# Strips of 32 columns on TensorE in three places of a Mamba-2 and mixture-of-experts layer

## Chip, cores and metric

The kernel runs on 8 cores of one Trainium2 chip (trn2). Each core computes one of eight pieces of 512 tokens (4 sequences of 1024 tokens, two cores for each). The time is the device time in microseconds (us) of the slowest core. A program on all cores is launched once; no core talks to another.

## What is computed

The input x is (4, 1024, 256). The layer gives x + mixer(xn) + experts(xn) with xn the layer norm of x. Cut to what matters here:

```python
# mixer: 32 heads of width 64, 8 groups of 4 heads, state 32, 2048 channels
z, xBC, dt = split((xn @ W_in + b_in) * mup_vector)
xBC = silu(causal_conv4(xBC)); x, B, C = split(xBC)
dt = softplus(dt + dt_bias); a = exp(-dt * exp(A_log))
state[t] = a[t] * state[t-1] + dt[t] * x[t] * B[t]        # per head, 64 x 32
y = state . C + D_param * x
y = y * silu(z)
y = y * rsqrt(mean(y * y over the 256 channels of the group) + 1e-5) * norm_w
mixer = y @ W_out + b_out
# experts: a shared one (704 wide, gated by a sigmoid), eight of width 176, the two likeliest weighted
probs = softmax(xn @ W_router.T); combine = the two largest of probs, else 0
experts = shared * sigmoid(.) + sum over e of combine[:, e] * (silu(xn Wg[e]) * (xn Wu[e])) @ Wd[e]
```

## The kernel before

Everything of a core lies in on-chip memory with channels on the 128 partitions and its 512 tokens along the row. Products of weights are made of 16-bit halves in three TensorE instructions (L570, L571, L572 in `pairs`); the rest are 32-bit products, for each of which the profile holds two records, or 16-bit ones.

**Queues.** Each engine has its own list of instructions in a fixed order, written by hand; semaphores join them. The list MAIN sets one order for all engines in the first part: `feed p` and `prev p` carry the 18 channel blocks (pairs p) of the tokens ahead of the core's own through projection, convolution and state; `own p` does so for the core's tokens; `experts n` does one of 17 blocks of 128 hidden channels. What an engine reaches stands in its way until its waits are met. PSUM has 8 banks: two accumulators (`acc_bank`), three in ring a (gates, conv inputs, transposed x) and three in ring d (up projections, weights `bc`, states, results `wo`).

**Previous tokens.** `prev_step(p)` on TensorE makes the state products of pair p-3 (`prev_states`, L671) and turns the blocks of pair p-2 (L658). Each block of 128 channels holds two heads; a head's state is 32 rows by 64 columns of the bank `prev_state`, a sum over four chunks of 128 tokens. ScalarE applies SiLU (L1035) and copies the turned block to `x_tok`, two buffers (L1041); VectorE does the taps of the convolution (L1499, L1501) and copies history (L1514). `take_state` on VectorE waits for all of them.

**Experts.** For a block n, TensorE projects `gate` and `up`, then lays the routing weights of the block's 128 channels over a bank (L724): 16-bit weights of 9 experts in three parts, so 27 rows (`cmbb`), times a selection of columns. A block that spans several experts gets a 128-column product for its first and one of 32 columns for each part that differs. VectorE multiplies (L1601, L1607), ScalarE and GpSimd split the result in halves (L1080, L1261), TensorE projects down (L570 to L572 with wd). ScalarE copies conv inputs (L1016, L1018).

**Scan.** 32 steps s of `mix` (L820, L826) follow; from step 17 some also project blocks 0 to 7 of z. ScalarE's L1148, VectorE's L1693 and L1704 serve each step.

**Tail.** y is gated by silu(z) in 16 blocks (`gate_y`, L1713); while TensorE projects the blocks 8 to 15 of z (L570 to L572 with late), ScalarE takes them (L1163) and squares y (L1194). The odd blocks 1, 3, 5, 7 are squared on VectorE (L1716). GpSimd adds the two squares of a group (L1336), TensorE sums each group over its channels by four products with one moving column (`square_sum`, L948), with the 128 x 128 squares as weights; VectorE scales (`group_squares`, L1720), GpSimd takes the root for four groups at a time (L1340, kept in `gv`). The result is `times_w_out` (L958), 16 banks' worth in ring d, each added to the total by `add_share` on VectorE (L1737), which waits for the root of its group. Groups 0 to 3 use root 0, groups 4 to 7 root 1. Then the output is stored.

```python
            for n in range(Z_AHEAD, NX - 2):
                gate_input(n)
            square_sum(0)
            square_sum(1)
            gate_input(NX - 2)
            square_sum(2)
            square_sum(3)
            gate_input(NX - 1)
```

## Time and profile before

| what | us |
|---|---|
| median of 3 runs (371.58 to 372.31) | 372.04 |
| the profiled execution, its own time | 374.32 |
| its span on the slowest core (core 1) | 372.5 |
| spans of the eight cores | 365.7 to 372.5 |
| TensorE busy; share of the chain that ended last | 321.5; 51% |
| VectorE busy; share of the chain | 272.6; 21% |
| ScalarE busy | 200.2 |
| GpSimd busy | 124.6 |

The span runs from the first to the last instruction of a core; the profiled execution took 1.8 us more than its longest span, and 2.3 us more than the median. PE is TensorE's matmul, PEld its weight load, DVE VectorE, ACT ScalarE, POOL GpSimd. The length of a PE record includes the way through the array, so records overlap; how long a product holds the engine is read from start to start, or from the chain, whose pieces don't overlap.

### The profile page before, as it was taken

The page shows a single profiled execution, that of the slowest core. Times are in us where ns is not written, and L with a number is a line of the kernel's source. Part 1 is how long each engine was busy: PE and PEld are TensorE (multiplying, and loading weights), DVE is VectorE, ACT ScalarE, POOL GpSimd, SP SyncE. Part 2 cuts the span into 40 slices and gives each one's busy share as a digit, 9 for nine tenths or more (in the row PEclk, how much of TensorE's full clock was granted, in tenths as well). Part 3 has the DMA queues.
Part 4 walks back from the last instruction along what each step waited for, and adds up shares of the span by engine and source line. Part 5 has one row for each costly group of instructions (what it writes and reads, how often), then busy time and mean ns, then how long its engine had stood idle before and what let it go on. Part 6 is the DMA issues. An engine that isn't in the chain of part 4 may idle for free.

```text
span 372.5 us, 6608 instructions; the slowest of 8 cores (365.7 to 372.5 us)
## 1 busy us (share of the span) xinstructions
PE 321.5 (86%) x2565; PEld 209.0 (56%) x2565; DVE 272.6 (73%) x527; ACT 200.2 (54%) x363; POOL 124.6 (33%) x99
## 2 busy tenths in 40 slices
PE   0647959858499996999999799998999999997996
PEld 0517624424165653643444356886878877576985
DVE  2287389889788959979999945769899635983343
ACT  1292191383947793768785644445665567861000
POOL 1155304133532143084335233432445220445200
PEclk9966998998789999899999989998999999998999
DMA  7991520000000000001000055107110010000001
GB/s 191 327 332 71 166 75 0 0 1 2 0 3 0 2 2 1 2 1 57 2 0 0 0 139 202 31 3 255 30 30 15 19 29 0 2 0 0 2 0 56
DMA packets 7934, 19.05 MB, mean 51 GB/s; under 512 B 992, under 2 KB 5600, under 8 KB 7008
## 3 DMA queue, kind: packets, MB, share of 16 engines
q1 hardware_dynamic: 7904, 18.65, 15.8%
q8 instruction: 20, 0.33, 0.4%
q14 instruction: 10, 0.08, 0.1%
HBM read 17.59 MB, written 1.05 MB: 50 GB/s over the span
## 4 chain that ended last, share of the span: by engine, by line
PE 51%; DVE 21%; ACT 4%; issue 4%; POOL 2%; DVEq 0%; ACTq 0%; POOLq 0%
PE bank L958 7%; DVE arena L1501 6%; PE bank L570 6%; PE bank L572 6%; PE bank L571 6%; PE bank L826 5%; PE bank L820 4%; DVE xbc L1713 3%; PE bank L671 3%; PE bank L774 2%; PE bank L782 2%; PE bank L792 2%; DVE late L1501 2%; PE bank L783 2%; DVE hist L1514 1%
## 5 line engine op out<-in xcount | busy, mean ns | idle before, releaser
L1501 DVE SCALAR_TENSOR_TENSOR arena<-arena,parm 128x512 f32<-128x512 f32 x87 | 67.0, 816 | 3.1 <-ACT arena L1018 2.5
L1148 ACT ACTIVATE arena<-bank,da 128x128 f32<-128x128 f32 x128 | 36.5, 371 | 31.9 <-PE bank L783 25.1
L1016 ACT ACTIVATE arena<-bank,ev_bias,ev_scale 128x512 f32<-128x512 f32 x29 | 22.4, 780 | 31.7 <-PE bank L572 18.0
L1704 DVE SCALAR_TENSOR_TENSOR xbc<-xbc,parm,bank 128x128 f32<-128x128 f32 x64 | 19.3, 344 | 20.4 <-PE bank L826 20.1
L958 PE MATMUL bank<-gu_l,xbc 128*128 128x256 f32 x128 | 31.1, 405 | 0.0
L1261 POOL TENSOR_TENSOR arena<-arena 128x512 f16<-128x512 f32 (+1 forms) x9 | 15.3, 1696 | 39.7 <-ACT arena L1080 39.7
L1737 DVE SCALAR_TENSOR_TENSOR wd_l<-bank,gv,wd_l 128x256 f32<-128x256 f32 x32 | 13.9, 479 | 19.9 <-PE bank L958 17.8
L958 PEld LDWEIGHTS bank<-gu_l,xbc 128*128 128x128 f32 x128 | 25.8, 204 | 4.0
L570 PE MATMUL bank<-xh,gu_h 128*128 128x512 f16 (+1 forms) x68 | 26.4, 389 | 1.6 <-DVE arena L1601 1.2
L571 PE MATMUL bank<-xl,gu_h 128*128 128x512 f16 (+1 forms) x68 | 26.4, 388 | 0.0
L572 PE MATMUL bank<-xh,gu_l 128*128 128x512 f16 (+1 forms) x68 | 26.4, 388 | 0.0
L820 PE MATMUL bank<-arena 128*128 128x128 f32 x128 | 21.4, 291 | 1.8 <-DVE arena L1612 1.8
L570 PE MATMUL bank<-late,wx_h 128*128 128x512 f16 (+1 forms) x40 | 16.0, 406 | 7.7 <-DVE wx_l L1397 4.9
L1601 DVE SCALAR_TENSOR_TENSOR arena<-bank,in_scale,arena 128x512 f32<-128x512 f32 (+1 forms) x17 | 12.6, 744 | 13.1 <-issue 5.6
L1693 DVE TENSOR_TENSOR arena<-arena,bank 128x512 f32<-128x512 f32 x32 | 21.7, 681 | 0.6 <-PE bank L774 0.6
L1309 POOL TENSOR_TENSOR arena<-arena 128x512 f32<-128x512 f32 x8 | 11.1, 1386 | 31.6 <-ACT arena L1136 31.6
L826 PE MATMUL bank<-arena 128*64 128x128 f32 x256 | 21.5, 290 | 0.0
L1501 DVE SCALAR_TENSOR_TENSOR late<-late,parm 128x512 f32<-128x512 f32 x27 | 20.0, 741 | 0.0
L820 PEld LDWEIGHTS bank<-arena 128*128 128x128 f32 x128 | 17.9, 196 | 3.7 <-DVE arena L1612 2.2
L1270 POOL TENSOR_TENSOR arena<-sc,cf 128x1024 f32<-128x1024 f32 x8 | 15.2, 1902 | 13.9 <-PE bank L826 13.9
L620 PE MATMUL bank<-xbc 128*128 128x128 bf16 (+1 forms) x110 | 10.5, 256 | 10.6 <-DMA xbc<-w_x 10.5
L1261 POOL TENSOR_TENSOR late<-arena,late 128x512 f16<-128x512 f32 x8 | 12.1, 1522 | 21.8 <-ACT late L1080 21.8
(253 smaller groups left out, 824.3 us busy)
## 6 DMA issues: line engine op xcount, KB each, us to landing
xbc<-w_x SPq DMA_DIRECT2D x4, 640.0 KB, 10.6
xbc<-w_down SPq DMA_DIRECT2D x1, 2176.0 KB, 10.5
arena<-c_rows SPq DMA_DIRECT2D x32, 64.0 KB, 2.1
gu_h<-w_z SPq DMA_DIRECT2D x1, 2048.0 KB, 9.1
gu_l<-w_out SPq DMA_DIRECT2D x1, 2048.0 KB, 8.9
xbc<-w_gu SPq DMA_DIRECT2D x1, 1152.0 KB, 22.1
arena<-x SPq DMA_DIRECT2D x2, 512.0 KB, 9.0
xbc<-w_gu SPq DMA_DIRECT2D x1, 1024.0 KB, 15.1
```

Of the source, the lines that this page charges most:

```text
L570: mm(o, wh, rh, start=start, stop=False)
L571: mm(o, wh, rl, start=False, stop=False)
L572: return mm(o, wl, rh, start=False, stop=stop)
L820: mm(b[:, span(pr)], sbd[:, g, pr * P:(pr + 1) * P], crep[:, g, :], start=pr == 0, stop=False, skip_group_check=True)
L826: last = mm(b[HP * e:HP * (e + 1), span(pr)], xd[:, (4 * g + h) * HP:(4 * g + h + 1) * HP], mb[s % 2][:, span(h)], start=False, stop=True, ...
L958: last = mm(b[:, j * D:(j + 1) * D], xbc[:, n, span(2 * k + j)], wo[:, n, :], start=n == 2 * g, stop=n == 2 * g + 1)
L1016: ins = fn(u[n % RU][:, TAPS - 1:UW], b[:, :], ACT.Identity, bias=ev_bias[:, j:j + 1], scale=ev_scale[:, j:j + 1])
L1148: ins = fn(lb[s % 2][:, span(h)], b[:, span(h)], ACT.Exp, bias=da_own[:, q, 4 * g + h:4 * g + h + 1])
L1261: gp.tensor_tensor(hl[f % DOWN_LAG][0:m, :], hin[f % 2][0:m, :], hh[f % DOWN_LAG][0:m, :], ALU.subtract).then_inc(s_hl.sem, 1)
L1501: ins = v.scalar_tensor_tensor(a, uu[:, j:j + TT], w, a, ALU.mult, ALU.add)
L1693: v.tensor_tensor(mb[s % 2].rearrange("p (h i) -> p h i", h=4), lb[s % 2].rearrange("p (h i) -> p h i", h=4), acc_bank[g // 4][:, span(k)] ...
L1704: ins = v.scalar_tensor_tensor(xx, xx, d_par[:, 2 * g + k:2 * g + k + 1], b[:, span(k)], ALU.mult, ALU.add)
```

## The change

Four edits.

1. `prev_states` now takes a group of four heads (two blocks) at once, and goes over the four chunks outside and the four heads inside: products that follow each other write 32 different partitions each. The products are the same. It waits for both x_tok blocks; ScalarE waits for the earlier group instead of the earlier block.
2. The routing weights of a block are laid down by one product of 96 rows for every block. `cmbb` has 96 rows, zeroed at the start by one GpSimd memset; seven blocks with several experts take a 96 x 128 selection that comes by a new transfer `pick` behind `cb` on the same queue; TensorE waits for both transfers after `small_products`.
3. The sums of squares are made by weights of 32 columns of ones over the squares as 512 moving columns: four groups go to the four strips of 32 partitions of `acc_bank[k]`, first the even blocks, then the odd. The sums stand as rows, so VectorE copies the bank (`take_sum_rows`, L1770 of the changed kernel), TensorE turns it by four transposes (`turn_sums`), and `group_squares` reads one column in 32.
4. The odd squares of blocks 1, 3, 5, 7 go from VectorE to GpSimd, and GpSimd's seven additions go away. In the tail the two sums stand elsewhere among the z blocks.

```diff
+        KB = 3 * H
         sel = {}
         for n in (H, E + 1):
-            sel[n] = cb[0:3 * n, o:o + n]
+            sel[n] = cb[0:KB, o:o + n]
             o += n
-        seltail = cb[0:3 * (E + 1), o:o + P]
+        seltail = cb[0:KB, o:o + P]
         ev_scale = sb("ev_scale", [P, NIN], F32)
...
+        pick = early(len(MIXED) * P // 2).bitcast(BF16)[0:KB, :].rearrange("p (n m) -> p n m", n=len(MIXED))
...
-        cm = carve(G * P).rearrange("p (g i) -> p g i", g=G)
+        cm_flat = carve(G * P)
+        cm = cm_flat.rearrange("p (g i) -> p g i", g=G)
+        sum_rows = [cm_flat[:, k * TT:(k + 1) * TT] for k in range(2)]
...
+            sp.dma_start(pick, picks.bitcast(BF16)).then_inc(s_cb, 16)
...
                     last = nc.tensor.transpose(b[:, span(q)], xs[j % (2 * LAG)][:, span(q)], ident)
                 last.then_inc(s_pbt if j < NB else a_full.sem, 1)
 
-            def prev_states(j):
-
-                if j == NB:
+            def prev_states(g):
+
+                j = NB + 2 * g
+                if g == 0:
                     pe.wait_ge(s_pbw, NB)
                     pe.wait_ge(d_done.sem, d_done.at(before_state))
-                pe.wait_ge(a_done.sem, a_done.at(("pxt", j)))
-                g, first = divmod(2 * (j - NB), 4)
-                for e in range(2):
-                    h = first + e
-                    for q in range(Q):
+                pe.wait_ge(a_done.sem, a_done.at(("pxt", j + 1)))
+                for q in range(Q):
+                    for h in range(4):
+                        e = q * P + h % 2 * HP
                         last = mm(prev_state[S * h:S * (h + 1), g * HP:(g + 1) * HP], prev_bp[q][:, g, h, :],
-                                  x_tok[j % 2][:, q * P + e * HP:q * P + (e + 1) * HP], start=q == 0, stop=q == Q - 1,
+                                  x_tok[(j + h // 2) % 2][:, e:e + HP], start=q == 0, stop=q == Q - 1,
                                   skip_group_check=True)
                 last.then_inc(s_pstate, 1)
 
@@ -682,9 +689,8 @@
                     conv_input(("pu", n), PREV_ORDER[n], 0)
 
             def prev_step(p):
-                for n in pair(p - LAG - 1, NPREV):
-                    if n >= NB:
-                        prev_states(n)
+                if NB <= 2 * (p - LAG - 1) < NPREV:
+                    prev_states(p - LAG - 1 - NB // 2)
                 for n in pair(p - LAG, NPREV):
                     prev_turn(n)
 
...
                     pe.wait_ge(d_done.sem, d_done.at("comb"))
                 b = d_slot(("bc", n))
 
-                def weights_onto(rows, pick):
-                    return mm(b[rows, :], pick, cmbb[0:3 * (E + 1), :], start=True, stop=True, skip_group_check=True)
-
-                parts = PARTS[4 * n:4 * n + 4]
-                if parts[0] > E:
-                    o = 32 * (parts[0] - E - 1)
-                    last = weights_onto(slice(0, m), seltail[:, o:o + m])
+                first = PARTS[4 * n]
+                if n in MIXED:
+                    chosen = pick[:, MIXED.index(n), :]
+                elif first > E:
+                    chosen = seltail[:, 32 * (first - E - 1):32 * (first - E - 1) + m]
                 else:
-                    last = weights_onto(slice(0, P), sel[E + 1][:, parts[0]:parts[0] + 1].broadcast_to([3 * (E + 1), P]))
-                    for j, part in enumerate(parts):
-                        if part == parts[0]:
-                            continue
-                        if part > E:
-                            pick = seltail[:, 32 * (part - E - 1):32 * (part - E)]
-                        else:
-                            pick = sel[E + 1][:, part:part + 1].broadcast_to([3 * (E + 1), 32])
-                        last = weights_onto(slice(32 * j, 32 * j + 32), pick)
-                last.then_inc(d_full.sem, 1)
+                    chosen = sel[E + 1][:, first:first + 1].broadcast_to([KB, P])
+                mm(b[0:m, :], chosen, cmbb[:, :], start=True, stop=True).then_inc(d_full.sem, 1)
 
             def experts_down(n):
                 m = rows_of(n)
...
                     small_products()
-                    pe.wait_ge(s_cb, 16)
+                    pe.wait_ge(s_cb, 2 * 16)
                 if what == "gram":
...
-            def square_sum(g):
-
-                squares = [sz[2 * g]]
-                if g < G - 1:
-                    pe.wait_ge(s_pair.sem, s_pair.at(g))
-                else:
-                    pe.wait_ge(s_sq.sem, s_sq.at(NX - 1))
-                    squares.append(sz[2 * g + 1])
-                if g % GH == 0:
-                    pe.wait_ge(s_m.sem, s_m.at(G * (Q - 1) + g + GH - 1))
+            def square_sums(k):
+
+                pe.wait_ge(s_m.sem, s_m.at(G * (Q - 1) + GH * k + GH - 1))
+                for e in range(2):
+                    if k == 0 and e:
+                        pe.wait_ge(s_odd.sem, s_odd.at(GH - 1))
+                    for g in range(GH * k, GH * (k + 1)):
+                        if k or e == 0:
+                            pe.wait_ge(s_sq.sem, s_sq.at(2 * g + e))
+                        r = S * (g % GH)
+                        last = mm(acc_bank[k][r:r + S, :], one[:, 0:1].broadcast_to([P, S]), sz[2 * g + e], start=e == 0,
+                                  stop=e == 1, skip_group_check=True)
+                last.then_inc(s_rows, 1)
+
+            def turn_sums(k):
+
+                pe.wait_ge(s_taken, k + 1)
                 for q in range(Q):
-                    k = q * GH + g % GH
-                    for part in squares:
-                        last = mm(acc_bank[g // GH][:, k:k + 1], part[:, span(q)], one[:, 0:1], start=part is squares[0],
-                                  stop=part is squares[-1], skip_group_check=True)
-                last.then_inc(s_gs.sem, 1)
+                    last = nc.tensor.transpose(acc_bank[k][:, span(q)], sum_rows[k][:, span(q)], ident)
+                last.then_inc(s_gs, 1)
 
             def times_w_out(g, k):
 
...
                                   stop=n == 2 * g + 1)
                 last.then_inc(d_full.sem, 1)
 
-            for n in range(Z_AHEAD, NX - 2):
+            for n in range(Z_AHEAD, NX):
+                if n == Z_AHEAD + 5:
+                    square_sums(0)
+                if n == Z_AHEAD + 7:
+                    turn_sums(0)
                 gate_input(n)
-            square_sum(0)
-            square_sum(1)
-            gate_input(NX - 2)
-            square_sum(2)
-            square_sum(3)
-            gate_input(NX - 1)
             pe.wait_ge(s_normed, 1)
             for g in range(G):
                 for k in range(2):
                     times_w_out(g, k)
-                for late in {0: [4], 1: [5], 2: [6, 7]}.get(g, []):
-                    square_sum(late)
+                if g == 1:
+                    square_sums(1)
+                if g == 2:
+                    turn_sums(1)
         @block.scalar
         def _(act):
             fn = nc.scalar.activation
...
                 if j - 2 >= NB:
-                    act.wait_ge(s_pstate, j - 2 - NB + 1)
+                    act.wait_ge(s_pstate, (j - NB) // 2)
                 fn(x_tok[j % 2], a_bank[a_full.pos[("pxt", j)] % RA][:, :], ACT.Copy).then_inc(a_done.sem, 1)
...
+            gp.memset(cmbb[:, :], 0.0)
             gp.memset(one[:, :], 1.0).then_inc(s_zero, 1)
...
-            def add_pair(g):
-                if g < GH:
-                    pool.wait_ge(s_odd.sem, s_odd.at(g))
-                    pool.wait_ge(s_sq.sem, s_sq.at(2 * g))
-                else:
-                    pool.wait_ge(s_sq.sem, s_sq.at(2 * g + 1))
-                gp.tensor_tensor(sz[2 * g], sz[2 * g], sz[2 * g + 1], ALU.add).then_inc(s_pair.sem, 1)
-
             def group_roots(k):
                 pool.wait_ge(s_gv.sem, s_gv.at(k))
                 gp.tensor_tensor(gv[:, k, :], gv[:, k, :], half[:, 0:1].broadcast_to([P, Q * GH]), ALU.pow).then_inc(s_pow.sem, 1)
 
-            for g in range(GH):
-                add_pair(g)
+            for n in range(1, Z_AHEAD, 2):
+                pool.wait_ge(s_y.sem, s_y.at(n))
+                gp.tensor_tensor(sz[n], xbc[:, n, :], xbc[:, n, :], ALU.mult).then_inc(s_odd.sem, 1)
             group_roots(0)
-            for g in range(GH, G - 1):
-                add_pair(g)
             group_roots(1)
 
...
                     v.tensor_tensor(xbc[:, n, :], xbc[:, n, :], sz[n], ALU.mult).then_inc(s_y.sem, 1)
-                    if n % 2 and n < Z_AHEAD:
-                        dve.wait_ge(s_y.sem, s_y.at(n))
-                        v.tensor_tensor(sz[n], xbc[:, n, :], xbc[:, n, :], ALU.mult).then_inc(s_odd.sem, 1)
 
             def group_squares(k):
-                dve.wait_ge(s_gs.sem, s_gs.at(GH * k + GH - 1))
-                v.tensor_scalar(gv[:, k, :], acc_bank[k][:, 0:Q * GH], float(G) / DS, EPS, ALU.mult, ALU.add).then_inc(s_gv.sem, 1)
+                dve.wait_ge(s_gs, k + 1)
+                v.tensor_scalar(gv[:, k, :], acc_bank[k][:, :].rearrange("p (n s) -> p n s", s=S)[:, :, 0], float(G) / DS, EPS,
+                                ALU.mult, ALU.add).then_inc(s_gv.sem, 1)
 
             def add_result(k):
 
@@ -1774,10 +1764,20 @@
 
 
 
-            gate_y(range(Z_AHEAD, NX - 2))
+            def take_sum_rows(k):
+
+                dve.wait_ge(s_rows, k + 1)
+                v.tensor_copy(sum_rows[k], acc_bank[k][:, :]).then_inc(s_taken, 1)
+
+            gate_y([Z_AHEAD, Z_AHEAD + 1])
+            take_sum_rows(0)
+            gate_y([Z_AHEAD + 2, Z_AHEAD + 3])
             group_squares(0)
+            gate_y([Z_AHEAD + 4, Z_AHEAD + 5])
             gate_y([NX - 2, NX - 1])
             for g in range(G):
+                if g == GH - 2:
+                    take_sum_rows(1)
                 if g == GH - 1:
                     group_squares(1)
                 for k in range(2):
...
     constb = np.concatenate([np.eye(P), np.where(i[:, None] > i, -32768.0, 0.0)] + sel + [tail], axis=1)
-    constb = np.ascontiguousarray(constb.astype(f).view(np.uint32) >> 16).astype(np.uint16)
+    picks = []
+    for n in MIXED:
+        for part in PARTS[4 * n:4 * n + 4]:
+            at = 32 * (part - E - 1)
+            picks.append(tail[:, at:at + 32] if part > E else np.repeat(sel[1][:, part:part + 1], 32, axis=1))
+    picks = np.concatenate(picks, axis=1)[:3 * H]
+    constb, picks = [np.ascontiguousarray(a.astype(f).view(np.uint32) >> 16).astype(np.uint16) for a in (constb, picks)]
 
```

On TensorE, at the third pair of previous tokens ahead of expert block 5 (bank 7 holds the states; late, cf and cb hold constants and x), before:

```order
L671 MATMUL bank<-out_t,arena 32x64 [waits a_done,d_done,s_pbw]
L671 MATMUL bank<-out_t,arena 32x64 x7
L671 MATMUL bank<-out_t,arena 32x64 [waits a_done]
L671 MATMUL bank<-out_t,arena 32x64 x7
L658 MATMUL bank<-cf,late 128x128 [waits a_done,s_psilu]
```

and with the change:

```order
L678 MATMUL bank<-out_t,arena 32x64 [waits a_done,d_done,s_pbw]
L678 MATMUL bank<-out_t,arena 32x64 x15
L665 MATMUL bank<-cf,late 128x128 [waits a_done,s_psilu]
```

The second wait moved ahead of the first product; the sixteen products stay sixteen.

On TensorE in the tail, from behind the z block 12 (wx_h, wx_l, wd_h and wd_l hold the squares), before, where the first two sums follow z block 13:

```order
L948 MATMUL bank<-one,wx_h 128x1 [waits s_m,s_pair]
L948 MATMUL bank<-one,wx_h 128x1 x3
L948 MATMUL bank<-one,wx_h 128x1 [waits s_pair]
L948 MATMUL bank<-one,wx_h 128x1 x3
L570 MATMUL bank<-xh,late 128x512 [waits a_done]
```

and with the change, where they follow z block 12:

```order
L941 MATMUL bank<-wx_h,one 32x512 [waits s_sq,s_m]
L941 MATMUL bank<-wx_h,one 32x512 [waits s_sq] x2
L941 MATMUL bank<-wx_l,one 32x512 [waits s_sq]
L941 MATMUL bank<-wx_h,one 32x512 [waits s_odd]
L941 MATMUL bank<-wx_h,one 32x512
L941 MATMUL bank<-wx_l,one 32x512 x2
L577 MATMUL bank<-xh,late 128x512 [waits a_done]
```

The sums of groups 0 to 3 now stand in one piece, with a wait for all of GpSimd's squares in its middle, ahead of the z blocks 13 to 15.

On GpSimd in the tail, before:

```order
L1336 TENSOR_TENSOR wx_h<-wx_h 128x512 [waits s_sq,s_odd]
L1336 TENSOR_TENSOR wx_h<-wx_h,wx_l 128x512 [waits s_sq,s_odd]
L1336 TENSOR_TENSOR wx_l<-wx_l 128x512 [waits s_sq,s_odd]
L1340 TENSOR_TENSOR gv<-gv,half 128x16 [waits s_gv]
L1336 TENSOR_TENSOR wx_l<-wx_l 128x512 [waits s_sq]
L1336 TENSOR_TENSOR wd_h<-wd_h 128x512 [waits s_sq] x2
L1340 TENSOR_TENSOR gv<-gv,half 128x16 [waits s_gv]
```

and with the change:

```order
L1337 TENSOR_TENSOR wx_h<-xbc 128x512 [waits s_y,s_cs]
L1337 TENSOR_TENSOR wx_h<-xbc 128x512 [waits s_y]
L1337 TENSOR_TENSOR wx_l<-xbc 128x512 [waits s_y] x2
L1333 TENSOR_TENSOR gv<-gv,half 128x16 [waits s_gv] x2
```

Four squares stand where seven additions stood, and nothing stands between the two roots.

## Rows read from the trace of the kernel before

**Rows 1.** The chain that ended last, previous tokens: start us, us, engine and line.

```profile
102.49 2.21 PE bank L671 x32
...
112.94 1.32 PE bank L671 x32
...
129.19 0.60 PE bank L658 x4
```

**Rows 2.** Timeline of PE in the scan: start, us, what; strips alternating over heads.

```profile
235.66 1.10 PE L807 MATMUL bank<-arena 128*32 128x64 f32 x64
```

**Rows 3.** Timeline of PE: the weights of block 7, of one expert.

```profile
132.42 0.38 PE L572 MATMUL bank<-xh,gu_l 128*128 128x512 f16 x1
132.73 0.38 PE L724 MATMUL bank<-cmbb,cb 27*128 27x512 bf16 x1
133.05 0.39 PE L570 MATMUL bank<-late,wd_h 128*128 128x512 f16 x1
```

**Rows 4.** Timeline of PE: the weights of block 5, where two parts differ.

```profile
108.25 0.70 PE L724 MATMUL bank<-cmbb,cb 27*128 27x512 bf16 x3
108.88 0.39 PE L570 MATMUL bank<-arena,wd_h 128*128 128x512 f16 x1
```

**Rows 5.** Timeline of PE in the scan: products of 128 and of 96 rows.

```profile
229.24 0.22 PE L782 MATMUL bank<-cb 128*128 128x128 bf16 x1
229.30 0.22 PE L783 MATMUL bank<-cumb,cb 96*128 96x128 bf16 x1
229.35 0.22 PE L782 MATMUL bank<-cb 128*128 128x128 bf16 x1
```

**Rows 6.** Timeline of DVE: its waits, in brackets with what ended them.

```profile
109.31 0.75 DVE L1601 SCALAR_TENSOR_TENSOR arena<-bank,in_scale,arena 128x512 f32<-128x512 f32 x1 [1.66 <-PE bank L724]
...
117.91 0.75 DVE L1601 SCALAR_TENSOR_TENSOR arena<-bank,in_scale,arena 128x512 f32<-128x512 f32 x1 [1.11 <-PE bank L572]
...
166.01 5.58 DVE L1501 SCALAR_TENSOR_TENSOR arena<-arena,parm 128x512 f32<-128x512 f32 x7 [2.52 <-ACT arena L1018]
...
183.59 0.75 DVE L1501 SCALAR_TENSOR_TENSOR arena<-arena,parm 128x512 f32<-128x512 f32 x1 [0.56 <-ACT late L1018]
```

**Rows 7.** Timeline of PE: what follows two waits.

```profile
99.78 0.58 PE L570 MATMUL bank<-arena,wd_h 128*128 128x512 f16 x1 [5.27 <-DVE arena L1553]
100.16 0.63 PE L571 MATMUL bank<-arena,wd_h 128*128 128x512 f16 x1
...
147.69 0.39 PE L570 MATMUL bank<-xh,wx_h 128*128 128x512 f16 x1 [2.87 <-ACT out_t L1041]
```

**Rows 8.** Timeline of PE in the tail: first piece of z block 8, then results and a sum.

```profile
317.23 0.39 PE L570 MATMUL bank<-xh,late 128*128 128x512 f16 x1
...
331.64 3.62 PE L958 MATMUL bank<-gu_l,xbc 128*128 128x256 f32 x16
337.67 1.05 PE L948 MATMUL bank<-one,wx_l 128*128 128x1 f32 x8 [2.42 <-POOL wx_l L1336]
338.59 5.39 PE L958 MATMUL bank<-gu_l,xbc 128*128 128x256 f32 x16
...
350.75 18.35 PE L958 MATMUL bank<-gu_l,xbc 128*128 128x256 f32 x80
```

**Rows 9.** Windows: stretch, us, busy us (count) by engine, granted PE clock, DMA.

```profile
340.00:344.00 4.00, 4.00 (x14) 3.23 (x12) 0.87 (x2) 0.00 (x0) 0.07 (x1) 0.57 0.00 0
```

**Rows 10.** Timeline of DVE: the first gating, beside GpSimd additions, the last.

```profile
316.60 1.29 DVE L1713 TENSOR_TENSOR xbc<-xbc,wx_h 128x512 f32<-128x512 f32 x2 [0.51 <-ACT wx_h L1160]
...
323.88 3.43 DVE L1713 TENSOR_TENSOR xbc<-xbc,wx_l 128x512 f32<-128x512 f32 x2
...
332.94 1.42 DVE L1713 TENSOR_TENSOR xbc<-xbc,wd_l 128x512 f32<-128x512 f32 x2
```

**Rows 11.** Timeline of POOL: two additions beside DVE, and a root.

```profile
321.56 3.52 POOL L1336 TENSOR_TENSOR wx_h<-wx_h 128x512 f32<-128x512 f32 x2 [16.00 <-ACT wx_h L1194]
...
333.10 3.29 POOL L1340 TENSOR_TENSOR gv<-gv,half 128x16 f32<-128x16 f32 x1 [3.72 <-DVE gv L1720]
```

16 lines of the change are left out of this document (9 added, 7 removed).

## The prediction

> **What bounds it now.** I read the page first, then the chain of waits, then the timelines of the engines around the changed lines. TensorE holds 51% of the chain and VectorE 21%, as the page says, so a cut on TensorE is worth its full size only where VectorE also waits. From 102.5 to 129.8 us the chain is TensorE alone, the state strips among it [rows 1]; yet VectorE waits only 1.66 and 1.11 us there [rows 6]. Between 166 and 184 us it waits 2.52 and 0.56 us for conv inputs that come from TensorE through ScalarE [rows 6]; behind that it is the bound up to 212 us. The scan isn't touched. In the tail TensorE bounds again: 128 records of the last product, with a wait of 2.42 us for GpSimd's additions, which themselves stood behind the root of 3.29 us [rows 8, 11].
>
> **Edit 1, state strips.** A pair's 32 records take 1.32 us now and 2.21 us on the lower clock [rows 1]. The scan's states are the same product (128 rows, 32 columns of weights, 64 moving) with the heads in turn: 64 records in 1.10 us [rows 2], so 0.55 us for 32, and 1.1 on the lower clock. The edit saves 0.8 us a pair, eight times, and 1.1 where the clock is low. The wait for the second block comes first now; ScalarE copies both blocks one step earlier, so it costs nothing; if ScalarE were late, up to one copy, 0.6 us a pair.
>
> **Edit 2, routing weights.** A one-expert block takes 133.05 - 132.42 = 0.63 us from the product ahead of it to the one behind [rows 3]. A 96-row product stands between 128-row ones without a gap, 0.11 us for two of 128 columns [rows 5]; two of 512 columns are 0.44. So each block saves 0.19 us, and the seven mixed ones 0.31 more, as L724 takes 0.63 there and 0.32 alone [rows 3, 4]: 0.5 each, 5.4 us of TensorE in all. The transfer `pick`, 172 KB, and the memset fall at the start, 10 us and more before their readers; they cost nothing. If `pick` came late, the first expert block would wait for it: up to 1 us.
>
> **What of both reaches the end.** *102 to 130 us:* TensorE saves 1.1 + 3 x 0.8 + 2 x 0.5 = 4.5 us. VectorE can take only its two waits, 2.8 us; then it is the bound. Bounds: 1.1 (one wait closes) and 4.5 (all passes, as ScalarE's next piece waits for TensorE's transposes). I take 2.8, the row of the engine that comes next. *130 to 147 us:* a chain over ScalarE, GpSimd and VectorE; TensorE runs ahead and waits longer than the 2.87 us of before [rows 7]. *147 to 184 us:* TensorE saves 1.1 + 0.8 + 0.5 = 2.4 ahead of the 2.52 us wait, and 1.0 more ahead of the 0.56 us one. Against it: after a wait of 5.27 us the pieces of 512 columns came every 0.43 us at once [rows 7], and TensorE's new wait will be about that; after 2.87 us the first six were still at 0.22. Six pieces at 0.2 more are 1.2 us. So 2.4 - 1.2 + 0.6 = 1.8, and I add 0.2 for block 16, behind 212 us. Bounds: 0.5 and 3.1. From there VectorE is the bound, and the further savings on TensorE buy nothing.
>
> **Edits 3 and 4, the tail.** *Serial price:* a record of 256 32-bit columns takes 18.22 / 80 = 0.228 us (350.9 to 369.1) [rows 8], so one of 512 takes 0.43 to 0.45. Eight products are 16 records: 6.9 us in a row, and 1.7 us if four strips run fully side by side: the bounds. In the scan's states, the nearest in shape [rows 2], 64 columns took 0.017 us a record against 0.228 / 4 = 0.057 in a row, 3.3 times faster, start included; that would be 2.1, so I take 1.9. *VectorE:* it loses four squares (0.6 us each), and gains two copies (0.6). Beside a GpSimd operation a gating takes 1.7 us instead of 0.7, and the addition 1.76 instead of 1.26 [rows 10, 11]: each costs VectorE about 1.0 us. Before, four additions did that, now four squares. *Replay,* from 316.6 us, where gating starts [rows 10]: y3 is done at 320.2, y5 at 323.0, y7 at 325.2, and the last GpSimd square at 327.0. TensorE, from 317.2 at z blocks 8 to 12 of 1.3 us each [rows 8], waits from 323.7 until 325.3 for the even squares, works 0.9, waits until 327.0 for the odd ones, and is done at 328.0. z blocks 13 and 14 (1.3 each) end at 330.6, the transposes at 331.1; VectorE scales at 331.3, the root (3.3) is there at 334.7, against 336.4 before. z block 15 ends at 332.4, and the result products start there: 0.8 us later than before [rows 8]. From there TensorE doesn't wait: 128 records at 0.228 are 29.2, the second sums 1.9 and their transposes 0.6; the end is 332.4 + 31.7 = 364.1, against 350.9 + 18.2 = 369.1: 5.0 us saved. Half of it is the 2.42 us wait, and 1.7 the lower clock: after that wait sixteen records took 5.2 us instead of 3.6, at a granted 0.57 [rows 8, 9]. But now TensorE waits 1.6 and 0.8 us around 325 with little between; likely that brings the lower clock (1.2 instead of 2.4 GHz) there, for about 1.8 us. I take 5.0 - 1.8 = 3.2.
>
> The Trainium skill, page "TensorE: Matmul & The Clock Gate", section "Measured speedup vs the span model", gives 2.38 for three column tiles of 512 moving columns, where three would be full. By it, as an estimate, four strips would gain 3.2 and not 4, each sum would take 2.2 us, and the gain would be 0.6 us less. The scan's states show 3.3, for short products [rows 2].
>
> **Sum.** 2.8 + 2.0 + 3.2 = 8.0 us. Against the profiled execution's own 374.3 us that makes 366.3; the median of the runs shown lies 2.3 below it, at 372.04, so **364.0** there. 0.2%, about what a measurement of this kernel can tell from no change, is 0.7 us.
>
> **Rivals** (times against the median).
> - *All passes:* 4.5 + 3.1 + 5.0 = 12.6, no lower clock in the tail: 359.4. For: the chain from 102 to 130 is all TensorE. Against: VectorE's waits are shorter than 4.5. 0.17.
> - *VectorE takes it up:* the first stretches give 1.1 + 0.5 only, and the tail 3.2: 4.8, so 367.2. For: behind each of its waits VectorE works without a pause [rows 6], and a GpSimd split beside it can grow. 0.18.
> - *GpSimd's squares come late.* They stand in VectorE's densest stretch, and TensorE's z blocks 13 to 15, hence all the results, now queue behind them. If each square waits out two gatings (3.4 us instead of 1.7), the sums end 6.9 us later: 8.0 - 6.9 = 1.1 saved, 370.9. Against: VectorE runs dry behind y9, since it waits for those sums itself. 0.06. The Trainium skill, page "SBUF — State Buffer", section "SBUF: two separate sides", says that the pair of ports which the two share is locked for a whole instruction; by it each loses at most the other's length, which is the 1.7 us of a gating [rows 10] and not this case.
> - *The strips don't run side by side at 512 columns.* Then both sums take 6.9 us on the path instead of 1.9: 10.0 us more, 2.0 slower than before, 374.0. It decides from about 0.37 us a record (0.12 + 8.0 / 32). For: nothing in this trace has strips that long. Against: the scan's states [rows 2]. 0.07.
>
> **Numbers.** The forecast has 0.52. The range of 359.2 to 369.0 holds it, the second rival and most of the first, about 0.85 in all, and leaves out the last two. Faster by over 0.2% (below 371.3): 0.52 + 0.17 + 0.18 and 0.04 of the third rival, 0.91. Same: 0.03, from the last two. Slower: 0.06, what is left of the last and, if a square waits longer still, of the third.
>
> **What would show it.** Right: strips of a pair in 0.5 us; L724's successor in line 0.44 us behind its predecessor; VectorE without its four waits [rows 6]; the sums of squares in 1.7 to 2.2 us; the last 80 result records without a stop. Wrong: a new wait of ScalarE or VectorE between 102 and 130 us; result products that start after 334 us; records of the sums at 0.4 us; a clock that is low in more than one new place.

## The result, and the profile after: slower, and by a clock that nobody had counted

The changed kernel takes 380.99 us (median of 4 runs, 380.47 to 381.3) against 371.91 us of the kernel before beside it (371.58 to 372.31). The ratio is 1.0244, with a 95% interval of 1.0219 to 1.0268. The forecast was 364.0 us in a range of 359.2 to 369.0, so the prediction was wrong, in sign as well as in size.

In some executions, of either kernel, the cores of one or more pairs (0 and 1, 2 and 3, 4 and 5, 6 and 7) show a mean granted clock of 0.93 or less (rounded) where the others show 0.94 to 0.97, and are longer; below, such a pair is called *fallen*, and an execution with one a fallen execution. Of the kernel before none of the four above was fallen (by their times: wherever its cores are on record, its fallen executions took 376.5 us or more and the others 372.5 or less); of the changed kernel all four were. The cores of the profiled execution show it.

```profile
core 0: 360.1 us, clock 0.948
core 1: 359.7 us, clock 0.956
core 2: 377.4 us, clock 0.879
core 3: 377.2 us, clock 0.874
core 4: 357.8 us, clock 0.952
core 5: 357.6 us, clock 0.952
core 6: 379.1 us, clock 0.874
core 7: 378.7 us, clock 0.883
```

The time is that of the slowest core. Four cores finish at 357.6 to 360.1 us, where the kernel before had 365.7 to 372.5; four finish 19 us later. The page is that of core 6. Its clock row has nothing above an eight from slice 16 to slice 33 (each is 9.5 us, so from 142 to 313 us).

```profile
span 379.1 us, 6510 instructions; the slowest of 8 cores (357.6 to 379.1 us)
...
PEclk9968989889699998888888778886888889999999
...
PE 62%; DVE 12%; ACT 6%; issue 2%; POOL 0%; DVEq 0%; ACTq 0%; POOLq 0%
```

TensorE's part of the chain went from 51% to 62%, and VectorE's from 21% to 12%. Windows of PE give the granted clock by stretch (stretch, us, busy us and count, clock, DMA share, GB/s). First core 0, then core 6.

```profile
150.00:160.00 10.00, 10.00 (x77) 1.00 0.01 2
160.00:180.00 20.00, 18.04 (x84) 1.00 0.07 27
...
300.00:312.00 12.00, 12.00 (x113) 1.00 0.01 1
...
320.00:360.00 40.00, 36.55 (x183) 1.00 0.04 14
```

```profile
150.00:160.00 10.00, 10.00 (x72) 0.90 0.01 2
160.00:180.00 20.00, 20.00 (x78) 0.81 0.07 27
...
300.00:312.00 12.00, 12.00 (x121) 0.81 0.11 24
...
313.00:315.00 2.00, 2.00 (x22) 0.81 0.10 29
316.00:318.00 2.00, 2.00 (x33) 1.00 0.00 0
```

So a granted clock of 0.81, which is neither of the two levels of 1.2 and 2.4 GHz, stands from the experts' last blocks through the whole scan (with 1.2 GHz in between, twice for 3.4 us). The timeline of PE on core 6 has the instruction at which it begins: pieces of 512 columns start 0.22 us apart up to 154.61, and 0.26 us apart behind it.

```profile
154.39 0.39 PE L579 MATMUL bank<-xh,gu_l 128*128 128x512 f16 x1
154.61 0.44 PE L736 MATMUL bank<-cmbb,late 96*128 96x512 bf16 x1
154.87 0.44 PE L577 MATMUL bank<-arena,wd_h 128*128 128x512 f16 x1
```

It ends near 315.6 us, 161 us later. The kernel before has the same clock for short times, on cores 0 to 3 of its trace: for 3.5 to 3.9 us near 168 us, and again for 4.0 to 4.7 us near 360 us. Core 1 shows it, first the pace, then windows of PE; core 6 there has a clock of 1.00 in both places.

```profile
167.73 0.44 PE L572 MATMUL bank<-xh,gu_l 128*128 128x512 f16 x1
167.99 0.44 PE L570 MATMUL bank<-xh,gu_h 128*128 128x512 f16 x1
```

```profile
168.00:171.00 3.00, 3.00 (x13) 0.81 0.39 146
172.00:174.00 2.00, 2.00 (x11) 1.00 0.00 0
...
360.00:364.00 4.00, 4.00 (x17) 0.81 0.00 0
```

**Where the time went, stage by stage.** Four marks in VectorE's timeline cut the span: three of its pieces that take a gate (L1601 before, L1593 after), and the first gating of the tail (L1713 before, L1705 after). First the timeline of core 0, with the waits in brackets, then the last mark of core 6.

```profile
101.06 0.75 DVE L1593 SCALAR_TENSOR_TENSOR arena<-bank,in_scale,arena 128x512 f32<-128x512 f32 x1 [1.32 <-issue]
...
108.64 0.75 DVE L1593 SCALAR_TENSOR_TENSOR arena<-bank,in_scale,arena 128x512 f32<-128x512 f32 x1 [0.93 <-PE bank L736]
...
149.20 0.75 DVE L1593 SCALAR_TENSOR_TENSOR arena<-bank,in_scale,arena 128x512 f32<-128x512 f32 x1
...
161.40 7.29 DVE L1493 SCALAR_TENSOR_TENSOR arena<-arena,parm 128x512 f32<-128x512 f32 x7 [0.59 <-ACT arena L1018]
...
188.91 0.75 DVE L1593 SCALAR_TENSOR_TENSOR arena<-bank,in_scale,arena 128x512 f32<-128x512 f32 x1
...
311.83 3.34 DVE L1705 TENSOR_TENSOR xbc<-xbc,wx_h 128x512 f32<-128x512 f32 x4 [0.51 <-ACT wx_h L1160]
```

```profile
330.90 0.69 DVE L1705 TENSOR_TENSOR xbc<-xbc,wx_h 128x512 f32<-128x512 f32 x1 [0.50 <-ACT wx_h L1160]
```

| stretch, us (means over cores) | before, 8 cores | after, cores 0, 1, 4, 5 | after, cores 2, 3, 6, 7 |
|---|---|---|---|
| about 101 to 150 | 50.5 | 47.7 | 47.5 |
| about 150 to 190 | 39.4 | 39.3 | 40.3 |
| about 190 to the first gating | 124.3 | 123.1 | 142.0 |
| first gating to the end | 54.5 | 48.3 | 48.3 |

On cores that kept their clock the four stretches save 2.8 + 0.2 + 1.2 + 6.2 = 10.4 us (differences of the means before they were rounded). On fallen cores the second and third give back 1.0 + 18.9 = 19.9 us against their neighbours, in the same execution.

The changed lines themselves do what was forecast. In the timeline of PE on core 0, a mixed or plain block's weights are one record with its neighbours 0.22 us to each side, against 0.63 us for the two gaps before [rows 3]; 32 state products take 0.58 us, against 1.32 [rows 1]; and behind a wait of 4.65 us the pace is 0.43 us for a while, as forecast.

```profile
111.73 0.65 PE L678 MATMUL bank<-out_t,arena 128*32 128x64 f32 x32
112.31 1.09 PE L665 MATMUL bank<-cf,late 128*128 128x128 f32 x8
...
135.56 0.38 PE L579 MATMUL bank<-xh,gu_l 128*128 128x512 f16 x1
135.77 0.38 PE L736 MATMUL bank<-cmbb,cb 96*128 96x512 bf16 x1
135.99 0.38 PE L577 MATMUL bank<-arena,wd_h 128*128 128x512 f16 x1
...
145.00 0.39 PE L577 MATMUL bank<-xh,wx_h 128*128 128x512 f16 x1 [4.65 <-ACT out_t L1041]
...
145.76 0.63 PE L577 MATMUL bank<-xh,wx_h 128*128 128x512 f16 x1
146.19 0.63 PE L578 MATMUL bank<-xl,wx_h 128*128 128x512 f16 x1
...
326.41 7.07 PE L958 MATMUL bank<-gu_l,xbc 128*128 128x256 f32 x32
333.41 0.62 PE L941 MATMUL bank<-wx_l,one 128*32 128x512 f32 x1
...
335.26 3.72 PE L958 MATMUL bank<-gu_l,xbc 128*128 128x256 f32 x16
338.82 0.60 PE L949 MATMUL bank<-cf,arena 128*128 128x128 f32 x4
339.25 17.43 PE L958 MATMUL bank<-gu_l,xbc 128*128 128x256 f32 x80
```

The second sums take 335.26 - 333.41 = 1.85 us, and the 80 last results run without a stop, 0.218 us each. On core 6 of the kernel before, where the clock was 1.00, they took 0.219; the 18.35 us of core 1 [rows 8] hold the 4.7 us at 0.81.

```profile
347.30 17.51 PE L958 MATMUL bank<-gu_l,xbc 128*128 128x256 f32 x80
```

In the timeline of POOL on core 0 the last of GpSimd's squares ends at 320.61, 8.8 us behind the first gating; the row ahead of it is from 160 us and is spoken of below.

```profile
160.64 4.19 POOL L1271 TENSOR_TENSOR arena<-sc,cf 128x1024 f32<-128x1024 f32 x2
...
319.57 1.04 POOL L1337 TENSOR_TENSOR wx_l<-xbc 128x512 f32<-128x512 f32 x1 [0.63 <-DVE xbc L1705]
```

### The profile page after: what moved, and what is told of

It is laid out like the page before. It is cut to its first block, busy times and chain, and to the rows that moved or that the text cites. A ratio compares the mean times of both kernels' runs of the same rounds, so it can differ in the third digit from the quotient of the medians.

```text
span 379.1 us, 6510 instructions; the slowest of 8 cores (357.6 to 379.1 us)
## 1 busy us (share of the span) xinstructions
PE 330.0 (87%) x2519; PEld 206.0 (54%) x2519; DVE 271.9 (72%) x525; ACT 201.0 (53%) x363; POOL 122.0 (32%) x97
## 4 chain that ended last, share of the span: by engine, by line
PE 62%; DVE 12%; ACT 6%; issue 2%; POOL 0%; DVEq 0%; ACTq 0%; POOLq 0%
PE bank L577 10%; PE bank L579 9%; PE bank L578 9%; PE bank L958 7%; PE bank L822 5%; PE bank L816 4%; DVE arena L1493 3%; PE bank L770 3%; PE bank L778 2%; PE bank L788 2%; PE bank L779 2%; DVE hist L1506 1%; PE bank L678 1%; DVE arena L1491 1%; PE bank L665 1%
## 5 line engine op out<-in xcount | busy, mean ns | idle before, releaser
L1493 DVE SCALAR_TENSOR_TENSOR arena<-arena,parm 128x512 f32<-128x512 f32 x87 | 71.7, 870 | 7.0 <-ACT late L1018 3.8
L577 PE MATMUL bank<-xh,gu_h 128*128 128x512 f16 (+1 forms) x68 | 29.1, 428 | 2.0 <-DVE arena L1593 1.4
L579 PE MATMUL bank<-xh,gu_l 128*128 128x512 f16 (+1 forms) x68 | 29.1, 429 | 0.0
L578 PE MATMUL bank<-xl,gu_h 128*128 128x512 f16 (+1 forms) x68 | 29.0, 427 | 0.0
L958 PE MATMUL bank<-gu_l,xbc 128*128 128x256 f32 x128 | 28.2, 380 | 0.0
L816 PE MATMUL bank<-arena 128*128 128x128 f32 x128 | 24.2, 319 | 1.7 <-DVE arena L1604 1.7
L816 PEld LDWEIGHTS bank<-arena 128*128 128x128 f32 x128 | 20.4, 221 | 3.5 <-DVE arena L1604 1.8
L577 PE MATMUL bank<-xh,wx_h 128*128 128x512 f16 x40 | 17.4, 434 | 4.6 <-ACT out_t L1041 4.6
L778 PE MATMUL bank<-cb 128*128 128x128 bf16 x128 | 20.2, 239 | 0.0
L779 PE MATMUL bank<-cumb,cb 96*128 96x128 bf16 x128 | 20.2, 239 | 0.0
```

The costliest lines, as they stand in the source:

```text
L577: mm(o, wh, rh, start=start, stop=False)
L578: mm(o, wh, rl, start=False, stop=False)
L579: return mm(o, wl, rh, start=False, stop=stop)
L778: mm(b[:, span(h)], identb, maskneg, start=True, stop=False, skip_group_check=True)
L779: last = mm(b[:, span(h)], sel[H][:, 4 * g + h:4 * g + h + 1].broadcast_to([96, P]), cumb[:, span(q)], start=False, stop=True, skip_group_ ...
L816: mm(b[:, span(pr)], sbd[:, g, pr * P:(pr + 1) * P], crep[:, g, :], start=pr == 0, stop=False, skip_group_check=True)
```

## The experiments

Eighteen runs of fourteen kernels were made in five batches (the recorded expectations say "call"). The kernels of one batch share a chip and the runs of the kernel before; the five batches ran on five different chips. "Fallen" counts executions. What a fall costs differs: on the fallen cores of the kernel before the mean clock was never below 0.91 and it lost some 7 us, while in nearly all fallen executions of the changed kernel and its versions a pair had 0.89 or less and lost some 20 or more.

| batch | kernel | fallen | median us, all | those not fallen, us |
|---|---|---|---|---|
| result | before | 0 of 4 | 371.91 | 371.6 to 372.3 |
| | changed | 4 of 4 | 380.99 | none |
| 1 | before | 0 of 7 | 372.11 | 371.7 to 372.5 |
| | edit 1 alone | 3 of 5 | 389.06 | 368.1, 369.0 |
| | edit 2 alone | 0 of 4 | 370.03 | 369.0 to 370.5 |
| | edits 3 and 4 alone | 0 of 4 | 365.69 | 365.1 to 366.0 |
| | all but edit 1 | 0 of 4 | 363.66 | 361.7 to 363.8 |
| 2 | before | 2 of 8 | 372.0 | 371.7 to 372.3 |
| | zeros for the state products | 6 of 6 | 380.1 | none |
| | two strips | 5 of 5 | 378.58 | none |
| | last two groups in turn | 6 of 6 | 379.64 | none |
| | first six groups in turn | 5 of 6 | 378.34 | 363.2 |
| 3 | before | 7 of 11 | 378.43 | 371.4 to 372.4 |
| | changed | 6 of 6 | 380.82 | none |
| | all but edit 1 | 3 of 7 | 362.89 | 361.7 to 362.9 |
| | one wait, all in turn | 1 of 5 | 363.29 | 362.7 to 363.9 |
| | two waits, two strips | 6 of 8 | 379.57 | 362.5, 363.2 |
| 4 | before | 7 of 7 | 378.51 | none |
| | strips issued twice | 1 of 5 | 363.28 | 361.9 to 364.0 |
| | a quarter of the products | 2 of 4 | 369.4 | 361.5, 361.8 |
| | edits 3 and 4 alone | 2 of 4 | 370.36 | 365.5, 367.2 |
| 5 | before | 8 of 9 | 378.84 | 372.4 |
| | first six groups in turn | 2 of 5 | 364.18 | 363.4 to 364.2 |
| | strips issued twice | 0 of 5 | 362.43 | 362.3 to 363.5 |
| | strips with a gap | 1 of 5 | 362.38 | 361.9 to 363.1 |

### Batch 1: the edits apart

Edit 1 alone (the head loop inside, one wait a group), on the kernel before:

```diff
-                for e in range(2):
-                    h = first + e
-                    for q in range(Q):
+                for q in range(Q):
+                    for h in range(4):
```

> The kernel before with the new order of the state products alone. Theory A (the four strips side by side bring the 13/16 clock pace that half of the cores of the changed kernel show from 153 to 313 us): pieces of 512 columns every 0.26 us on some pairs of cores from about 153 us on, and a time of about 385 to 389 us. Theory B (the 96-row weight products, without the pauses of before, bring it): no such stretch, about 369.5 us. Theory C (any further density of TensorE brings it, each edit a bit): in between, the stretch in part of the executions or on fewer cores.

Edit 2 alone:

```diff
-                    last = weights_onto(slice(0, P), sel[E + 1][:, parts[0]:parts[0] + 1].broadcast_to([3 * (E + 1), P]))
+                mm(b[0:m, :], chosen, cmbb[:, :], start=True, stop=True).then_inc(d_full.sem, 1)
```

> The kernel before with the routing weights laid down by one 96-row product alone. Theory A (strips): no 0.26 us stretch, about 369.5 us. Theory B (weights): the stretch from 155 to 313 us on some pairs of cores, 385 to 389 us. Theory C (density): the stretch in part of the executions.

Edits 3 and 4 alone:

```diff
-            square_sum(0)
-            square_sum(1)
+                if n == Z_AHEAD + 5:
+                    square_sums(0)
```

> The kernel before with the new sums of squares and the odd squares on GpSimd alone. All theories: no 0.26 us stretch, since all that is changed lies behind the scan where the changed kernel is back at full pace. The undisturbed cores of the changed kernel took 48.3 us from the first gating to the end against 55.9 on the slowest core before; so about 7 us less, 365 us. A rival: the tail's gain stands only on cores of that kernel, and the sum is 3 to 5 us less, 367 to 369.

Edits 2, 3 and 4, that is the changed kernel with edit 1 undone:

```diff
-                pe.wait_ge(a_done.sem, a_done.at(("pxt", j + 1)))
+                pe.wait_ge(a_done.sem, a_done.at(("pxt", j)))
```

> The changed kernel with the old order of the state products. Theory A (strips): full pace on all cores, about 362 us. Theory B (weights): the 0.26 us stretch stays on some pairs, 381 to 383 us. Theory C (density): the stretch in part of the executions.

Measured, over executions that had not fallen: edit 1 a ratio of 0.9905 (0.9885 to 0.9925), edit 2 0.9939 (0.9917 to 0.996), the tail 0.9826 (0.9811 to 0.984), and edits 2 to 4 together 0.9761 (0.9734 to 0.9788). That is 3.5, 2.3, 6.5 and 8.9 us. Each edit is a gain by itself, and edits 2 to 4 beat both kernels: 363.66 us. Only the version with edit 1 had fallen executions (389.06, 389.18 and 401.62 us, with cores at 0.82 to 0.88), so the state products were taken apart next. None of the twelve other executions of changed versions in this batch had fallen.

### Batch 2: what of the state products

Two theories stood here. One: what the four strips at work together do brings the lower clock, so zeros for data, or fewer strips, would keep it up. The other: the timing does it. In the first version ScalarE copies the token block times zero, so that the carried states of the previous tokens become zero; this leaves their values out.

```diff
-                fn(x_tok[j % 2], a_bank[a_full.pos[("pxt", j)] % RA][:, :], ACT.Copy).then_inc(a_done.sem, 1)
+                fn(x_tok[j % 2], a_bank[a_full.pos[("pxt", j)] % RA][:, :], ACT.Copy, scale=0.0).then_inc(a_done.sem, 1)
```

> The changed kernel, but ScalarE copies the turned x of the previous tokens times zero, so the sixteen state products of each pair move zeros (the states of the tokens ahead of the core's own are left out of the result). Every instruction keeps its place and length. Theory A1 (what the four strips do in the array at once brings the 13/16 pace): gone with zeros, about 362 us in all executions. Theory A2 (it's the timing: TensorE is done with the strips earlier, waits longer ahead of 145 us and starts the conv inputs together with other cores): stays, 378 to 381 us.

Two strips at a time, still with one wait a group:

```diff
-                for q in range(Q):
-                    for h in range(4):
+                steps = [(q, 2 * t + e) for t in range(2) for q in range(Q) for e in range(2)]
+                for q, h in steps:
```

> The changed kernel with the state products alternating over two heads at a time, then the other two. A1: with half as many strips at work the pace stays full, or falls less often; the 32 records of a pair take about 0.9 us instead of 0.65; 362 to 363 us where undisturbed. A2: TensorE is still early, so some pairs of cores are slow, 378 to 381 us.

The last two of the eight groups in turn, and the first six in turn:

```diff
+                if g >= 6:
+                    steps = [(q, h) for h in range(4) for q in range(Q)]
```

> The changed kernel with the old order in the last two of the eight groups, those at 147 and 151 us, just ahead of the fall at 153 to 155 us. A1: what falls behind the strips is caused by them, so without the last two it doesn't fall, about 362.5 us. If instead the six earlier groups or their timing matter (A2): some pairs slow, 378 to 381 us.

```diff
+                if g < 6:
+                    steps = [(q, h) for h in range(4) for q in range(Q)]
```

> The changed kernel with the old order in the first six groups, the new one in the last two only. A1: the fall stays, behind the strips at about 151 us: some pairs slow, 379 to 383 us. A2: TensorE isn't early, so it doesn't fall: 363 to 364 us.

22 of 23 executions had fallen, while the kernel before on the same chip had 2 of 8. Zeros didn't help (6 of 6), and neither did two strips for four. The profiles brought a surprise as to the place: the clock fell near 110 us, not near 154, and it was back at full before the scan ended. Windows of PE on core 0 of the version with the first six groups in turn:

```profile
107.00:109.00 2.00, 2.00 (x11) 1.00 0.00 0
111.00:113.00 2.00, 2.00 (x32) 0.81 0.00 0
...
268.00:270.00 2.00, 2.00 (x32) 0.81 0.90 279
271.00:273.00 2.00, 2.00 (x65) 0.99 0.65 254
...
290.00:312.00 22.00, 22.00 (x303) 1.00 0.10 25
```

At 110 us that version has had no group side by side yet. So a fall there can't come from strips already run; it could come from the single wait a group, which all four versions share, or from this batch's chip.

The length of the low stretch is the same wherever it starts. In all seven profiles that have fallen cores (28 cores, in six kernels), it lasts 155 to 163 us, read from the granted clock in windows: here from 110.5 to 271 us, in the changed kernel's first trace from about 154 to 314 us on core 2 and from 154.6 to 315.6 on core 6. So it isn't the end of the scan that ends it.

### Batch 3: order or wait, with the changed kernel itself beside them

The version without edit 1 again:

> The changed kernel with the state products in their old order and with their old two waits a group, a second time, now beside the changed kernel itself on one chip. It was 363.7 us with no core at a lower clock; four variants timed later were 378 to 380 us with pairs of cores at 0.81 to 0.88. Theory 1 (what was changed at the state products decides whether the clock falls): again 362 to 365 us, all cores at 0.92 or more. Theory 2 (chance or the chip decides, and the earlier runs were lucky): 376 to 381 us in most runs, with pairs of cores below 0.9, as for the kernel in the row beside it.

The new single wait, and the products of each head in turn:

```diff
-                for q in range(Q):
-                    for h in range(4):
+                for h in range(4):
+                    for q in range(Q):
```

> The changed kernel with one wait a group, as now, but each head's four products one after another in all eight groups, as before. Theory 1a (the order side by side lowers the clock): 362 to 366 us, no pair of cores at 0.81. Theory 1b (the single wait a group, which gathers sixteen products behind one wait and empties the queue ahead of them, is what does it): 377 to 381 us, pairs of cores at 0.81 from about 110 or 153 us to the end of the scan. Theory 2 (chance or chip): as the changed kernel in this call, 377 to 381 us, whatever is undone.

The old two waits, and two heads alternating:

```diff
-                for e in range(2):
-                    h = first + e
-                    for q in range(Q):
+                for q in range(Q):
+                    for e in range(2):
+                        h = first + e
```

> The changed kernel with the old two waits a group, but within each pair of heads the products alternate over the two heads, so two strips run side by side. Theory 1a (order side by side): 376 to 381 us with pairs of cores at 0.81. Theory 1b (single wait): 362 to 365 us, no lower clock. Theory 2: as the changed kernel in this call.

The changed kernel again:

> The changed kernel once more, beside the three others on one chip. Theories 1a and 1b: 378 to 382 us, at least one pair of cores at 0.81 from about 153 us to the end of the scan in nearly every run. Theory 2: the share of runs with such pairs is the same in all four kernels of this call.

The single wait is cleared: with it and the old order one execution of five had fallen, and with the old wait and two strips six of eight. On one chip the two side-by-side orders had 12 of 14, the two versions in turn 4 of 12. The changed kernel is now at 10 of 10 over two sets of runs. But the kernel before had 7 of 11 in this batch, after 0 of 7 in batch 1: the chip or the hour has a large part in it, and the expectation of "all cores at 0.92 or more" for the version without edit 1 was missed in three executions of seven.

### Batch 4: strips without the saving, and the saving with a quarter of the strips

Each group's sixteen products issued twice, the second time over the first:

```diff
-                for q in range(Q):
+                for q in 2 * list(range(Q)):
```

> The changed kernel with each group's sixteen state products issued twice over (the second four rounds of strips overwrite the first), so that a group takes about as long as it did in turn, but in strips side by side all that time. Theory S (four strips at once are what brings the lower clock): every run has pairs of cores at 0.81, earlier or more of them than the changed kernel, 379 to 400 us, and cores that keep their clock at 361 to 364. Theory T (what matters is that TensorE gets through the stretch sooner and so denser, not what it runs side by side): about as often undisturbed as the version in turn, at least a third of the runs at 363 to 367 us.

Only the first of each head's four products, one head after the other; it leaves out three quarters of the carried state's sum:

```diff
-                for q in range(Q):
-                    for h in range(4):
+                for h in range(4):
+                    for q in range(1):
```

> The changed kernel with only the first of each head's four state products, the heads in turn; it leaves out three quarters of the carried state's sum. A group then takes no longer than in four strips, but no two products run side by side. Theory S: as the version in turn, most runs at 361 to 364 us, all cores at 0.94 or more. Theory T: the stretch is as short as in the changed kernel, so pairs of cores at 0.81 in nearly every run, 378 to 382 us.

> The sums of squares alone (both edits of the tail), a second time, on this call's chip. It was 365.7 us in four undisturbed runs. Theory S: 365 to 367 us in most runs, pairs of cores at a lower clock no more often than in the kernel before. If every edit that shortens the kernel raises how often the clock falls: more than half of the runs disturbed, 372 to 382 us.

The second version isn't what its expectation says. With one product for each head, products that follow each other go to four different strips, and they do run side by side. The timelines of PE on core 0 show it, first this version, then the one with one wait and all in turn:

```profile
109.50 0.32 PE L678 MATMUL bank<-out_t,arena 128*32 128x64 f32 x8
```

```profile
112.96 1.39 PE L678 MATMUL bank<-out_t,arena 128*32 128x64 f32 x32
```

A single one of these records takes 0.22 us, so from the first start to the last it is (0.32 - 0.22) / 7 = 0.014 us a record here, as in the changed kernel ((0.65 - 0.22) / 31), and (1.39 - 0.22) / 31 = 0.038 in turn. A version that saves the time without any two strips side by side was not run.

Theory S (the strips themselves) falls: twice the strips, and one fallen execution of five on a chip where the kernel before had seven of seven. Theory T (the time freed) isn't borne out either: with more time freed than in the changed kernel (its first stretch is 47.2 us, against 47.7), two of four kept their clock, where nearly all had been expected to fall. Four executions are few, and the changed kernel did not run beside them.

### Batch 5: a gap, and two repeats

TensorE waits for its own last product behind every group:

```diff
                 last.then_inc(s_pstate, 1)
+                pe.wait_ge(s_pstate, g + 1)
```

> The changed kernel with a wait of TensorE for its own last product behind each of the eight groups, so that its queue runs empty there: a gap instead of added work. Theory T: the gaps cost 0.1 to 0.3 us each, about 1 to 2 us of the stretch, half of what the strips had saved; then fewer disturbed runs than the changed kernel's ten of ten, and 362 to 365 us where undisturbed. Theory S (strips side by side decide): disturbed in every run, 378 to 382 us.

> The version with six groups in turn and the last two side by side, a second time. It had five disturbed runs of six, in a call that did not hold the version wholly in turn; that one was disturbed in four runs of sixteen in other calls. Theory C (how often the clock falls hangs on the chip or the hour as much as on the order): here most runs at 361 to 364 us. Theory O (even two groups side by side are enough): again four of five runs disturbed, 377 to 400 us.

> The version with each group's strips issued twice, a second time. It had one disturbed run of five. Theory T (the time freed in the stretch, not the strips, decides): again most runs at 361 to 364 us. Theory C: as often disturbed as the two others of this call.

The gap costs 0.17 us a group: on core 6 the transposes start 0.75 us behind the strips, where core 0 of the changed kernel had 0.58.

```profile
111.86 0.65 PE L678 MATMUL bank<-out_t,arena 128*32 128x64 f32 x32
112.61 1.09 PE L665 MATMUL bank<-cf,late 128*128 128x128 f32 x8
```

With the doubled strips it is 1.03 us (core 1 of the repeat). Both keep the changed order of the products, and together they had two fallen executions of fifteen, while the kernel before had 15 of 16 in the same two batches (falls of the smaller kind). The gapped version ran at 362.38 us (361.92 to 363.07 in four executions, 371.68 in the fifth). The version with six groups in turn had five of six in batch 2 and two of five here, so one version alone can move that far between batches. What would have closed the matter, the changed kernel beside the gapped one on one chip, was not run.

## Why the prediction was wrong

**The step that failed** is one that has no term in the sum: "The scan isn't touched." The forecast carried the scan and the end of the experts over at their old length. On two pairs of cores TensorE's granted clock was 0.81 there, from about 154 to 314 us, and that cost these cores 19.9 us against their neighbours in the same execution. The prediction counted two levels of the clock, and had a low one only as the answer to a wait. Its list of what would show it wrong held "a clock that is low in more than one new place", which is where it showed, but no rival gave it a price, and the only rival slower than before, strips that don't run side by side, did not occur. The warning was in the trace of before: 3.4 us at a pace of 0.26 us per 512 columns on core 1, and 4.7 us more of that clock near 360 us. The pace of 0.26 instead of 0.22 us makes TensorE's work a fifth longer; the 19.9 us that it cost over 160 us of the span are more than the whole sum of 8.0, and it deserved a rival.

**102 to 150 us: 2.8 forecast, 2.8 measured.** VectorE's 1.66 us wait shrank to 0.93 and its 1.11 us wait is gone; as forecast, the stretch got shorter by these two waits and not by the 4.5 us that TensorE was to save.

**150 to 190 us: 1.8 forecast, 0.2 measured, and behind 190 us: 0.2 forecast, 1.2 measured.** The mechanism was half right. VectorE's wait of 2.52 us fell to 0.59, but the stretch got hardly shorter. In the core 0 timeline above, the seven conv pieces behind that wait take 7.29 us, where there were 5.58 [rows 6]: they start at 161.40 and so run beside GpSimd's product of 160.64 to 164.83, which VectorE's longer wait had let pass before. The prediction had charged this price in the tail; here it stood only in the second rival, which had 0.5 us for this stretch. Some gain came back later, where the sum had block 16 alone. The two terms make 2.0 forecast against 1.3 (0.18 + 1.16).

**The tail: 3.2 forecast, 6.2 measured** (5.2 to 7.6, by the core of before that is taken). The clock of 1.2 GHz that was put there for 1.8 us did not come: core 0 is granted 1.00 throughout. Of the replay, the result products start 14.6 us behind the first gating instead of 15.8, as the last GpSimd square is done 8.8 and not 10.4 us behind it (1.04 us for one, priced at 1.7), and 128 records at 0.218 instead of 0.228 us give 1.3 more. The 0.228 was read from the one row of core 1 [rows 8] in which the clock was 0.81 for 4.7 us, so the clock that broke the forecast also stood unseen in one of its prices. With the 5.0 us of the replay these make 7.5, against 7.6 measured on that core. The sums took 1.85 us where 1.9 was forecast. The prediction set beside it an estimate from the Trainium skill, page "TensorE: Matmul & The Clock Gate", section "Measured speedup vs the span model", of 2.2 us a sum; the trace disagrees. Four strips of 512 columns side by side gain a factor of 3.7 here, start included (16 records in 1.85 us, against 6.9 in a row).

**Edit 1 was worth little beside edit 2.** By itself it gave 3.5 us where the clock held. Beside the others it gave about one at most, which these runs hardly resolve: gapped 361.9 to 363.1, without it 361.7 to 363.8. The profile of the version with one wait and all in turn has the reason: its stretch from 101 to 150 us takes 49.5 us, 1.8 more than the changed kernel's 47.7, and the next two take 39.1 and 122.2 (means over its cores), 0.2 and 0.9 less. What edit 1 saves early, VectorE mostly takes back later.

**Where the clock held, the range would have held, by some luck.** The 10.4 us saved there, taken from 371.91, make 361.5, inside 359.2 to 369.0; but 0.7 us less than forecast between 150 us and the first gating and 3.0 us more in the tail stand against each other in it.

**What is shown and what is open.** Shown: the loss is the clock, since cores of the same execution run the same program and take 123.1 or 142.0 us for the third stretch as they hold 1.00 or 0.81. Shown too: all but edit 1, and the changed kernel with a gap of 0.17 us a group, have most executions near 363 us. Contradicted: that the single wait, the values that the state products move, or four strips rather than two are needed for the fall. Open: what about the unbroken side-by-side order raises the share of falls. That it does so has two comparisons behind it, each on one chip (3 of 5 against 0 of 12 in batch 1, and 12 of 14 against 4 of 12 in batch 3), while the order with doubled strips fell once in ten; and the gap's effect rests on batches in which the changed kernel itself was not run. In which way the two cores of a pair stand to each other in time was not varied. Why a pair falls near 110 us in one batch and between 154 and 158 in another, and why the low clock then lasts about 160 us, was not found.

## What to carry to other kernels

Before an all-core kernel with a dense TensorE is made denser, look for a matmul pace of 0.26 us per 512 columns anywhere in its trace; if it is there, price 160 us at that pace as a rival (some 20 us here), even where the edit doesn't touch them. A trace without it clears nothing: the profiled execution of edit 1 alone had no such stretch, and three of its five executions had fallen. Judge such an edit by the spans and clocks of all cores in many executions and on more than one chip, not by the slowest core of one: here half of the cores were 10 us faster and the kernel 9 us slower. An edit that gives little once its neighbours are in is the first to take out again; edits 2, 3 and 4 alone, or all four with a wait behind each group, ran at 361.7 to 363.8 us in 12 of 16 executions.

## What the runs showed of the hardware that was not expected

- A granted clock of 0.81 comes in pairs of cores: (0, 1), (2, 3), (4, 5), (6, 7), never one core of a pair without the other in these runs. Single executions had it in one to four pairs. Six executions had cores at mean clocks of 0.79 to 0.84; one took 390 us and five 399 to 402 us. None of them was profiled. The 399 to 402 us are about what two such stretches would give, as an estimate from the 19.9 us that one of 160 us costs.
- It neither begins as soon as all cores are busy nor holds until the load ends: on all 28 profiled cores it lasted 155 to 163 us, whether it began near 110 or between 154 and 158 us. In the version with six groups in turn, core 0 is back at 1.00 while the scan goes on, with TensorE busy for all of the 22.00 us from 290 us.
- The same program can be free of it in one batch (0 of 7) and full of it in another (7 of 7), where a version of it ran free in four of five. The kernel before lost some 7 us when it fell (376.5 to 379.8 us, mean clock 0.91 to 0.93), the fallen cores of the changed one some 20 (0.87 to 0.89).
